# A two-layer attention and expert kernel on eight cores: idle TensorE products placed anew, late gates carried by DMA, weight bounding moved to GpSimd, the last root taken in pairs

## The chip, the cores and the metric

One Trainium2 chip, all eight of its cores. Every core runs the same program on its own order of the 32 batches. The time is the device time of one execution, which is that of the slowest core, in microseconds (us).

A core has a matrix engine (PE, TensorE) whose products land in PSUM (eight banks of 128 partitions by 512 floats), a vector engine (DVE), a scalar engine (ACT), GpSimd (POOL), a queue engine (SP), and 16 DMA engines. They run in parallel and wait for each other by semaphores.

## The reference, cut to what matters

`x` and `ctx` are [32, 128, 128].

```
x = x + attention0(layernorm(x), ctx)          # 16 heads of 8, with biases
x = x + ffn0(layernorm(x))                     # quantised, see below
x = x + attention1(layernorm(x), ctx)          # masked
x = x + moe1(layernorm(x))                     # 16 experts, top 4, and a shared one

def act_quant(x, c):  s = sigmoid(c) * max(abs(x)) / 127;  return clip(round(x / s), -128, 127) * s
def weight_quant(w):  s = max(abs(w), axis=1) / 127;       return clip(round(w / s), -128, 127) * s
def ffn0(x):
    xq = act_quant(x, clip_x)                  # the maximum is over all 32 batches
    h  = silu(xq @ weight_quant(w_gate).T) * (xq @ weight_quant(w_up).T)
    return act_quant(h, clip_down) @ weight_quant(w_down).T
def moe1(x):
    logits = x @ gate_w.T;  sel = top4(logits + expert_bias)
    g = softmax(logits[sel]) put back at sel, zero elsewhere      # [tokens, 16]
    return sum(g[:, e] * swiglu(x, w1[e], w3[e], w2[e])) + swiglu(x, sw1, sw3, sw2)
```

Both maxima of `ffn0` need all batches, so every core computes attention 0 and the gate and up products for all 32 batches. From the down product on it goes on with its own four batches (512 tokens).

## The kernel before

The program has four blocks, one after another: `layer(0)`, `ffn()`, `layer(1)`, `moe()`. Between two blocks all engines meet; each engine then runs its own list in the order in which the code stands. There is no scheduler.

**`layer(0)`** steps through `s` from -12 to 37. At a step a batch has its scores made (`scores`), an earlier one its exponentials (`scores_T`, `probs`), one more its product with V, and the batches `s - 5` and `s - 6` are normalised and added to `X` (`normalise`, `residual`, `stats_out`, `moments_out`). In the last steps DVE also quantises the FFN weights: `ffn_weights_vector` returns twelve `weight_steps`, two of which run at the end of each step from 31 on. `round_tiles` and `round_down` scale and round the weights in `WR` and `WDR`, and `clip_tiles` (L1130) and `clip_down` (L1133) subtract the rounding constant and bound the result. PE then turns the weights round (`ffn_weights_tensor`) and runs `WARM_LAST` = 13 idle products.

GpSimd normalises finished chunks of four batches (`normalise_out`, L426 to L434). For the last chunk DVE does it: `begin_root` copies mean and variance, `part_power` on GpSimd (L154) raises the variance to -0.5, `finish_root` on DVE (L160 to L164) makes one Newton step, and `normalise_last` scales the batches (L995) and takes their largest value (L999). It takes three batches first (`EARLY`), then the last one (`FINAL`), both after the last step. `chunk_max(6)` (L914) runs at step 36.

**`ffn()`** passes eight chunks of 512 tokens through gate and up products, SiLU and product, and maxima. After the last chunk PE waits for the maximum of all: `whole_amax` (L1356, L1358) turns and spreads it, `warm(WARM_DOWN)` runs 7 idle products, then come the twelve down products (L1402) and `WARM_AFTER_DOWN` = 11 idle products. `warm(n)` (L1069) multiplies a matrix of ones by itself n times; a 32-bit product stands as two records in the trace. Its result is read by nobody; it keeps PE at work.

**`layer(1)`** does the same attention for the own four batches, and begins with idle products and the turning of `XN` (L664).

**`moe()`** makes products in pairs of 16-bit parts: each 32-bit product is three 16-bit ones (`split_product`, L1527). For expert `j`, PE makes gate and up products (`gate_up`, six products), ACT the SiLU (L1627) and DVE their product `HU` (L1695). PE spreads the gates of expert `j` over all partitions (`spread_gates`, L1578: one product of the selector `SEL[:, j, :]` with the turned gates `GT`, into a PSUM bank), and DVE multiplies `HU` by that bank (`gate`, L1704, giving `HE`). ACT makes the 16-bit upper part `HH` (L1637), GpSimd the lower part `HLE` (`make_low`, L1521; DVE does it for experts 15 and 16), and PE the down product (`down_mm`, three products into one bank for all experts). Expert 16 is the shared one and has no gate. The gates come from the router: PE turns them (L1603) into bank 7, and ACT copies them to `GT` (L1654). `HE`, `HH`, `HLE` have four slots, so `gate(j)` waits for `make_low(j - 4)`.

## Time and profile before

| | us |
|---|---|
| median of three runs | 297.78 (297.09 to 297.93) |
| the profiled execution, whole | 299.12 |
| its span on the slowest core (core 5) | 297.3 |
| spans of the eight cores | 291.5 to 297.3 |
| PE / DVE / ACT / POOL busy, core 5 | 266.4 / 234.6 / 192.5 / 155.2 |

The profile is that of core 5. About 1.8 us of the time lie outside its span. The blocks on core 5: attention 0 to 176.8, the FFN to 219.8, attention 1 to 252.9, the experts to 297.3. "Granted clock" is the share of full speed (2.4 GHz) that TensorE was given; 0.50 is 1.2 GHz.

### The profile page before, as it was taken

What the parts mean: (1) busy time and instruction counts of PE and PEld (TensorE: products, weight loads), DVE (VectorE), ACT (ScalarE), POOL (GpSimd) and SP (SyncE); (2) the same over time, 40 slices, a digit from 0 to 9 for tenths busy, and PEclk for the clock granted to TensorE, in tenths of its full rate; (3) what the DMA queues carried; (4) which work ended last, traced back from release to release, by engine and by line L of the source; (5) the groups of instructions that cost most, each with busy time, mean ns of one, the idle gap of its engine ahead of it and who ended that gap; (6) DMA issues with size and microseconds to landing.
All of it is one profiled execution on the core that took longest, in us unless ns stands there. A gap on an engine that the chain in (4) does not pass through costs nothing. (4 is left out here: it accounts for less than half of the span.)

```text
span 297.3 us, 7000 instructions; the slowest of 8 cores (291.5 to 297.3 us)
## 1 busy us (share of the span) xinstructions
PE 266.4 (90%) x2428; PEld 166.0 (56%) x2428; DVE 234.6 (79%) x573; ACT 192.5 (65%) x404; POOL 155.2 (52%) x213
## 2 busy tenths in 40 slices
PE   8897989799999999999998877664779899999995
PEld 8763556566657566666655664221763367644442
DVE  4698799769999999999997974999669525688663
ACT  6327877667778788788776548997213573556553
POOL 8167818028879697897680413555027001206771
PEclk9999999989999999999997999999599999999999
DMA  7655665825285745646320000000003000000000
GB/s 161 188 129 126 192 172 147 208 71 152 85 210 142 194 140 130 174 134 181 107 57 1 3 2 0 1 0 0 2 1 106 5 0 2 3 0 0 0 3 35
DMA packets 26005, 24.27 MB, mean 82 GB/s; under 512 B 4145, under 2 KB 23794, under 8 KB 25970
## 3 DMA queue, kind: packets, MB, share of 16 engines
q1 hardware_dynamic: 21072, 18.91, 23.0%
q0 software_dynamic: 1008, 3.34, 4.9%
q10 hardware_dynamic: 3890, 1.57, 2.2%
q8 instruction: 20, 0.33, 0.5%
q14 instruction: 15, 0.12, 0.2%
HBM read 16.33 MB, written 7.34 MB: 80 GB/s over the span
## 5 line engine op out<-in xcount | busy, mean ns | idle before, releaser
L765 ACT ACTIVATE PT<-PS 128x512 f32<-128x512 f32 x144 | 82.6, 600 | 15.4 <-PE PS L588 13.7
L893 DVE TENSOR_REDUCE M<-PS 128x8 bf16<-128x1024 f32 x72 | 87.1, 1215 | 6.4 <-PE PS L569 5.7
L588 PE MATMUL PS<-QDW,KPB 97*128 97x512 f16 x144 | 55.2, 392 | 4.8 <-DMA QDW<-MT 2.8
L615 PE MATMUL PS<-PT,VR 128*25 128x128 f32 x1152 | 40.6, 282 | 0.0
L1069 PE MATMUL PS<-onesf 128*128 128x128 f32 x212 | 33.7, 312 | 3.1 <-PEq L1231 2.0
L1069 PEld LDWEIGHTS PS<-onesf 128*128 128x128 f32 x212 | 30.4, 222 | 5.1 <-issue 3.9
L615 PEld LDWEIGHTS PS<-PT,VR 128*25 128x25 f32 x1152 | 30.7, 106 | 2.4 <-issue 1.7
L569 PE MATMUL PS<-KD,HL 32*128 32x512 f16 x144 | 27.9, 385 | 1.3 <-ACT HL L741 0.8
L1521 POOL TENSOR_TENSOR HLE<-HE,HH 128x512 f16<-128x512 f32 x15 | 17.3, 1159 | 19.2 <-ACT HH L1637 19.0
L588 PEld LDWEIGHTS PS<-QDW,KPB 97*128 97x128 f16 x144 | 13.5, 97 | 24.4 <-issue 18.2
L426 POOL TENSOR_TENSOR NWT<-MV,CONST 128x4 f32<-128x4 f32 x14 | 2.8, 197 | 45.1 <-DVE KD L872 25.5
L784 ACT COPY OT<-PS 128x256 f32<-128x256 f32 x36 | 13.4, 372 | 17.2 <-PE PS L615 17.2
L154 POOL TENSOR_TENSOR RSTD<-VAR,CONST 128x3 f32<-128x3 f32 (+2 forms) x5 | 3.9, 774 | 39.4 <-DVE VAR L149 38.4
L881 DVE RECIPROCAL REC<-PS 128x16 f32<-128x16 f32 x36 | 9.1, 252 | 16.8 <-PE PS L627 16.4
L627 PEld LDWEIGHTS PS<-packed,OT 128*128 128x128 f32 x144 | 19.4, 194 | 3.6 <-ACT OT L784 1.0
L627 PE MATMUL PS<-packed,OT 128*128 128x72 f32 x144 | 20.8, 266 | 0.2 <-ACT OT L784 0.2
L741 ACT ACTIVATE HL<-PS,packed 128x512 f16<-128x512 f32 x17 | 11.7, 687 | 8.9 <-PE PS L536 5.3
L1436 ACT ACTIVATE SL<-PS,SWX 128x512 f32<-128x512 f32 (+1 forms) x24 | 16.7, 764 | 0.0
L1382 PE MATMUL PS<-XQ,WGT 128*128 128x512 bf16 (+1 forms) x24 | 9.5, 397 | 7.2 <-ACT XQ L1427 3.6
L569 PEld LDWEIGHTS PS<-KD,HL 32*128 32x128 f16 x144 | 6.8, 91 | 16.2 <-issue 6.6
L642 PE MATMUL PS<-packed,OF 128*128 128x128 f32 x72 | 14.7, 286 | 0.4 <-ACT OF L789 0.4
L1695 DVE TENSOR_TENSOR HU<-PS,SLE 128x512 f32<-128x512 f32 x17 | 11.5, 688 | 4.4 <-PE PS L1527 4.2
(227 smaller groups left out, 598.5 us busy)
## 6 DMA issues: line engine op xcount, KB each, us to landing
k_scratch<-HL SPq DMA_DIRECT2D x27, 128.0 KB, 3.3
q_scratch<-HL SPq DMA_DIRECT2D x27, 128.0 KB, 3.6
KPB<-k_scratch SPq DMA_DIRECT2D x9, 384.0 KB
QDW<-q_scratch SPq DMA_DIRECT2D x36, 96.0 KB
CX<-in_ctxT SPq DMA_DIRECT2D x9, 256.0 KB, 6.0
X<-in_x SPq DMA_DIRECT2D x6, 256.0 KB, 4.2
w_raw<-in_w POOLq DMA_DIRECT2D x6, 256.0 KB, 5.2
w_raw<-in_w POOLq DMA_DIRECT2D x3, 320.0 KB, 3.9
```

The source lines that it names most:

```text
L569: ins = nc.tensor.matmul(bank[at + k], HL[rows, u, q_hi, tok], KD[rows, u, :, tok], start=first, stop=True, tile_position=(rows.start, 0))
L588: nc.tensor.matmul(bank[2 + g % 2], KP[u][0:MROW + 1, g, tok], QD[u][0:MROW + 1, g, :, tok], start=first, stop=True).then_inc(st_mm, 1)
L615: ins = nc.tensor.matmul(bank[4][32 * c:32 * c + VS, half * S:(half + 1) * S], values[:, start:start + VS], PT[:, b % 2, n // HG, n % HG * ...
L627: ins = nc.tensor.matmul(bank[6][:, half * NP * VW:(half + 1) * NP * VW], OT[:, b % 2, half * S:(half + 1) * S], used_rows, start=True, st ...
L642: nc.tensor.matmul(bank[7][:, S:S + D], OF[:, b % 2, :], WO[:, L, :], start=True, stop=True).then_inc(proj, 1)
L741: ins = nc.scalar.activation(HL[:, u, part, :], src, ACT.Identity, bias=bqk[:, weights, bias:bias + 1])
L765: nc.scalar.activation(PT[:, b % 2, g, :], bank[2 + g % 2], ACT.Exp, scale=SCALE).then_inc(exped, 1)
L784: nc.scalar.copy(OT[:, b % 2, :], bank[4][:, 0:2 * S]).then_inc(ot_kept, 1)
L893: nc.vector.tensor_reduce(M[:, b % 2, 2 * HG * half:2 * HG * (half + 1)], PS[:, at:at + 1024].rearrange("p (h t) -> p h t", t=S), AX.X, AL ...
L1069: nc.tensor.matmul(at, onesf[:, :], onesf[:, :], start=True, stop=True)
L1436: nc.scalar.activation(SL[0:rows, m % RING, :], bank[m % 2][0:rows, :], ACT.Silu, scale=SWX[0:rows, i:i + 1]).then_inc(silu, 1)
L1521: return engine.tensor_tensor(HL[:, j % SLOTS, :], hidden(j), HH[:, j % SLOTS, :], ALU.subtract)
```

## The change

It has four parts.

1. **Idle products.** `WARM_MAXIMA` = 15 new ones between the last gate and up product and the maximum of the FFN; `WARM_AFTER_DOWN` goes from 11 to 17, `WARM_LAST` from 13 to 10.
2. **Gates by DMA.** `spread_gates` remains for experts 0 to 5. For 6 to 15, one product with `SEL[:, :, 0]` leaves the sixteen gate rows in bank 7, ACT copies them to `GROWS`, SP stores them in DRAM (32 KB), waits, and issues five loads, each of two rows to all 128 partitions (512 KB), into memory that attention used (`QDW`, `KPB`). `gate(j)` reads its row there and waits for the load.
3. **Bounding on GpSimd.** `clip_tiles` and `clip_down` leave DVE; `ffn_weights_pool` does them after GpSimd's last `normalise_out`. DVE's list of weight steps has ten entries, so `diagonal` and the two sigmoid steps come a place or two earlier.
4. **The last root in pairs.** In layer 0, `EARLY0` has batches 28 and 29 and `FINAL0` has 30 and 31. The root of the first pair begins at step 35, and the pair is normalised at step 36, ahead of `residual(31)`. `chunk_max(6)` moves from step 36 to 35.

```
-        WARM_START, WARM_FILL, WARM_LAST, WARM_FFN, WARM_DOWN, WARM_L1, WARM_MOE = 20, 3, 13, 7, 7, 4, 5
-        WARM_AFTER_DOWN, WARM_STEP, WARM_TAIL, WARM_HEAD = 11, 1, 2, 2
+        WARM_START, WARM_FILL, WARM_LAST, WARM_FFN, WARM_DOWN, WARM_L1, WARM_MOE = 20, 3, 10, 7, 7, 4, 5
+        WARM_AFTER_DOWN, WARM_STEP, WARM_TAIL, WARM_HEAD = 17, 1, 2, 2
+        WARM_MAXIMA = 15
...
+                            ffn_weights_pool(pool)
+                            part_power(pool, EARLY0, early_root0)
+                            part_power(pool, FINAL0, final_root0)
...
+                            if first and o - 2 == nb - 2:
+                                normalise_last(EARLY0, early_root0)
+                            if o - 2 == nb - (3 if first else 2):
+                                dve.wait_ge(agg1, o - 1)
+                                begin_root(MV1, nb - OB, EARLY0 if first else EARLY, early_root0 if first else early_root)
...
-                                    if s == min(4 * c + CB + TL + 6, LAST - 2):
+                                    if s == min(4 * c + CB + TL + 6, LAST - 3):
...
+                            largest_of(EARLY0, chunks - 1)
+                            normalise_last(FINAL0, final_root0)
+                            largest_of(FINAL0, chunks)
...
+        def ffn_weights_pool(pool):
+
+            pool.wait_ge(chain, ROUNDED_STEPS)
+            nc.gpsimd.tensor_scalar(WR[:, :, :], WR[:, :, :], MAGIC, QMAX, ALU.subtract, ALU.min).then_inc(quantised, 1)
+            nc.gpsimd.tensor_scalar(WDR[:, :], WDR[:, :], MAGIC, QMAX, ALU.subtract, ALU.min).then_inc(quantised, 1)
...
+                        warm(WARM_MAXIMA)
                         for m in range(NC * NI - RING, NC * NI):
...
+            FIRST_ROW, ROWS_AT_ONCE = 6, 2
+            ROW_LOADS = (E - FIRST_ROW) // ROWS_AT_ONCE
...
+                        pe.wait_ge(g_kept, 1)
+                        pe.wait_ge(padded_gates, 2)
+                        nc.tensor.matmul(rbank[0:E, :], SEL[:, :, 0], GT[:, :], start=True, stop=True).then_inc(rows_mm, 1)
...
-                            if j != SHARED:
+                            if j < FIRST_ROW:
                                 spread_gates(j)
...
+                        act.wait_ge(rows_mm, ROWS_MM)
+                        nc.scalar.copy(GROWS[:, :], rbank[0:E, :]).then_inc(rows_kept, 1)
...
+                        sp.wait_ge(rows_kept, ROWS_KEPT)
+                        sp.dma_start(g_scratch, GROWS[:, :]).then_inc(rows_stored, 16)
+                        sp.wait_ge(rows_stored, ROWS_MOVED)
+                        for n in range(ROW_LOADS):
+                            first = FIRST_ROW + n * ROWS_AT_ONCE
+                            rows = g_scratch[first:first + ROWS_AT_ONCE, :].rearrange("e t -> (e t)")
+                            sp.dma_start(row_pair(n), rows.partition_broadcast(P)).then_inc(row_in[n], 16)
...
-                            dve.wait_ge(spread, j + 1)
-                            nc.vector.tensor_tensor(HE[:, j % SLOTS, :], HU[:, j % RING, :], gbanks[j % 2][:, :],
+                            if j < FIRST_ROW:
+                                dve.wait_ge(spread, j + 1)
+                                gate_of_all = gbanks[j % 2][:, :]
+                            else:
+                                dve.wait_ge(row_in[(j - FIRST_ROW) // ROWS_AT_ONCE], ROWS_MOVED)
+                                gate_of_all = gate_row(j)
+                            nc.vector.tensor_tensor(HE[:, j % SLOTS, :], HU[:, j % RING, :], gate_of_all,
```

In the order of PE's program, the place in `moe()` where the gates have been made. Before (`XHR` and `XLR` are the parts of the input, `GT` the turned gates):

```order
L1603 MATMUL PS<-identh,GG 32x128 [waits half_identity,gates]
L1603 MATMUL PS<-identh,GG 32x128 x3
L1527 MATMUL PS<-XHR,experts_hi 128x512 [waits e_silu]
L1527 MATMUL PS<-XLR,experts_hi 128x512
L1527 MATMUL PS<-XHR,experts_lo 128x512
L1527 MATMUL PS<-XHR,experts_hi 128x512 [waits e_product]
L1527 MATMUL PS<-XLR,experts_hi 128x512
L1527 MATMUL PS<-XHR,experts_lo 128x512
L1578 MATMUL PS<-GT,SEL 128x512 [waits gates_padded,gates_kept]
```

After:

```order
L1630 MATMUL PS<-identh,GG 32x128 [waits half_identity,gates]
L1630 MATMUL PS<-identh,GG 32x128 x3
L1635 MATMUL PS<-GT,SEL 16x512 [waits gates_padded,gates_kept]
L1554 MATMUL PS<-XHR,experts_hi 128x512 [waits e_silu]
L1554 MATMUL PS<-XLR,experts_hi 128x512
L1554 MATMUL PS<-XHR,experts_lo 128x512
L1554 MATMUL PS<-XHR,experts_hi 128x512 [waits e_product]
L1554 MATMUL PS<-XLR,experts_hi 128x512
L1554 MATMUL PS<-XHR,experts_lo 128x512
L1605 MATMUL PS<-GT,SEL 128x512 [waits gates_padded,gates_kept]
```

The product that makes the rows, and its wait for `gates_kept`, now stand ahead of the six products of `gate_up(7)`, where the wait stood behind them.

PE again, at the end of the FFN, before (`AMX` holds the maxima, `HQ` the quantised hidden values):

```order
L1356 MATMUL PS<-packed,AMX 1x128 [waits up_last_kept,silu_done,hidden_made,h_amax_part]
L1358 MATMUL PS<-AMX,onesf 128x1 [waits amax_of_row]
L1069 MATMUL PS<-onesf 128x128 x7
L1402 MATMUL PS<-WDT,HQ 128x128 [waits h_dve_integers]
L1402 MATMUL PS<-WDT,HQ 128x128 x3
L1402 MATMUL PS<-WDT,HQ 128x128 [waits h_integers]
L1402 MATMUL PS<-WDT,HQ 128x128 x3
L1402 MATMUL PS<-WDT,HQ 128x128 [waits h_dve_integers]
L1402 MATMUL PS<-WDT,HQ 128x128 x3
L1069 MATMUL PS<-onesf 128x128 x11
```

After:

```order
L1077 MATMUL PS<-onesf 128x128 x15
L1365 MATMUL PS<-packed,AMX 1x128 [waits up_last_kept,silu_done,hidden_made,h_amax_part]
L1367 MATMUL PS<-AMX,onesf 128x1 [waits amax_of_row]
L1077 MATMUL PS<-onesf 128x128 x7
L1412 MATMUL PS<-WDT,HQ 128x128 [waits h_dve_integers]
L1412 MATMUL PS<-WDT,HQ 128x128 x3
L1412 MATMUL PS<-WDT,HQ 128x128 [waits h_integers]
L1412 MATMUL PS<-WDT,HQ 128x128 x3
L1412 MATMUL PS<-WDT,HQ 128x128 [waits h_dve_integers]
L1412 MATMUL PS<-WDT,HQ 128x128 x3
L1077 MATMUL PS<-onesf 128x128 x17
```

Fifteen idle products now stand ahead of the maximum and seventeen instead of eleven behind the down products.

DVE at the end of layer 0, before, from the normalising of the last batch on: batch 31 is normalised at L881, `residual(31)` is the second L901.

```order
L881 RECIPROCAL REC<-PS 128x16
L883 TENSOR_TENSOR OQ<-PS,REC 128x128
L901 TENSOR_TENSOR X<-PS,X 128x128
L905 BN_STATS STATS<-X 128x6
L909 BN_AGGR MV<-STATS 128x2
L148 COPY MEAN<-MV 128x3
L149 TENSOR_SCALAR VAR<-MV 128x3
L1140 TENSOR_SCALAR SIG<-SIG 128x2
L1144 RECIPROCAL SIG<-SIG 128x2
L914 TENSOR_REDUCE CMX<-X 128x1
L901 TENSOR_TENSOR X<-PS,X 128x128
```

After, the same place (line numbers are shifted by three; L884 is L881, L904 is L901):

```order
L917 TENSOR_REDUCE CMX<-X 128x1
L884 RECIPROCAL REC<-PS 128x16
L886 TENSOR_TENSOR OQ<-PS,REC 128x128
L904 TENSOR_TENSOR X<-PS,X 128x128
L908 BN_STATS STATS<-X 128x6
L912 BN_AGGR MV<-STATS 128x2
L160 TENSOR_TENSOR NWS<-RSTD 128x2
L162 SCALAR_TENSOR_TENSOR NWS<-NWS,VAR 128x2
L164 SCALAR_TENSOR_TENSOR RSTD<-NWS,RSTD 128x2
L923 TENSOR_SCALAR X<-X,MEAN,RSTD 128x128 x2
L904 TENSOR_TENSOR X<-PS,X 128x128
```

The largest of chunk 6 (L917) now stands ahead of the normalising of batch 31, and the pair's root and scaling (L160 to L923) ahead of `residual(31)`, the last L904.

## Rows read from the trace of the kernel before

**Rows 1.** Spans and granted clock of the cores, cores 2 and 5.
```profile
core 2: 295.7 us, clock 0.971
...
core 5: 297.3 us, clock 0.977
```

**Rows 2.** Chain that ended last, in the experts: start us, us, what.
```profile
266.33 0.33 PE PS L1603 x4
...
269.78 0.22 PE PS L1578
...
289.64 4.55 PE PS L1527 x21
```

**Rows 3.** ACT's timeline: start us, us, line, operation, out<-in, shapes, count, idle before.
```profile
266.69 0.57 ACT L1654 CAST GT<-PS 32x512 f16<-32x512 f32 x1 [0.42 <-PE PS L1603]
```

**Rows 4.** DVE's groups by form, the gate products: busy, mean ns, idle before.
```profile
L1704 DVE TENSOR_TENSOR HE<-HU,PS 128x512 f32<-128x512 f32 x16 | 10.9, 685 | 3.4 <-PE PS L1578 3.4
```

**Rows 5.** GpSimd's timeline in the experts.
```profile
276.08 2.33 POOL L1521 TENSOR_TENSOR HLE<-HE,HH 128x512 f16<-128x512 f32 x2 [0.28 <-ACT HH L1637]
...
290.33 1.16 POOL L1521 TENSOR_TENSOR HLE<-HE,HH 128x512 f16<-128x512 f32 x1 [0.69 <-ACT HH L1637]
```

**Rows 6.** GpSimd's timeline late in layer 0.
```profile
165.59 1.04 POOL L433 TENSOR_TENSOR X<-X,MV 128x512 f32<-128x512 f32 x1
...
171.65 0.85 POOL L154 TENSOR_TENSOR RSTD<-VAR,CONST 128x3 f32<-128x3 f32 x1 [3.90 <-DVE VAR L149]
173.49 0.55 POOL L154 TENSOR_TENSOR RSTD<-VAR,CONST 128x1 f32<-128x1 f32 x1 [0.99 <-DVE VAR L149]
```

**Rows 7.** DVE's timeline late in layer 0.
```profile
165.72 1.11 DVE L1126 TENSOR_SCALAR WDR<-WDR,ISW 128x352 f32<-128x352 f32 x1
...
169.31 0.31 DVE L1133 TENSOR_SCALAR WDR<-WDR 128x352 f32<-128x352 f32 x1
...
172.34 0.28 DVE L901 TENSOR_TENSOR X<-PS,X 128x128 f32<-128x128 f32 x1
...
175.29 0.15 DVE L160 TENSOR_TENSOR NWS<-RSTD 128x1 f32<-128x1 f32 x1
...
176.24 0.29 DVE L999 TENSOR_REDUCE CMX<-X 128x1 f32<-128x128 f32 x1
```

**Rows 8.** PE's timeline around the end of the FFN.
```profile
204.64 0.38 PE L1386 MATMUL PS<-XQ,WGT 128*96 128x512 bf16 x1
209.60 0.37 PE L1356 MATMUL PS<-packed,AMX 128*1 128x128 f32 x1 [4.58 <-DVE AMX L1294]
...
210.85 3.36 PE L1069 MATMUL PS<-onesf 128*128 128x128 f32 x14
214.00 1.49 PE L1402 MATMUL PS<-WDT,HQ 128*128 128x128 bf16 x12
...
220.06 1.13 PE L1069 MATMUL PS<-onesf 128*128 128x128 f32 x8 [1.95 <-PEq L1231]
...
252.94 1.13 PE L1587 MATMUL PS<-packed,X 128*128 128x128 f32 x8 [0.55 <-PEq L327]
```

**Rows 9.** DVE's timeline at the FFN's maximum.
```profile
208.89 0.18 DVE L1292 TENSOR_REDUCE CMS<-CM 128x3 f32<-128x24 f32 x1
```

**Rows 10.** Busy time and granted clock (before last) in one stretch, core 5.
```profile
210.00:212.00 2.00, 1.66 (x7) 1.65 (x8) 1.10 (x5) 0.27 (x1) 0.00 (x0) 0.50 0.04 8
```

**Rows 11.** The same for core 2, early in attention 1.
```profile
219.00:222.00 3.00, 2.78 (x9) 1.83 (x8) 0.49 (x2) 1.38 (x5) 2.91 (x3) 0.50 0.00 0
```

**Rows 12.** Core 2, line L1292: durations ns, first to last start.
```profile
L1292 DVE TENSOR_REDUCE CMS<-CM x1: 177/177/177, 206.3 to 206.3; 128x3 f32<-128x24 f32 x1
```

**Rows 13.** Core 2, line L1587: durations ns, first to last start.
```profile
L1587 PE MATMUL PS<-packed,X x8: 275/275/348, 251.3 to 252.2; 128*128 128x128 f32 x8
```

**Rows 14.** DMA issues: KB each, median us to landing.
```profile
outT<-YT ACTq DMA_DIRECT2D x1, 256.0 KB, 2.1
```

**Rows 15.** Core 5, one early microsecond: last columns DMA share and GB/s.
```profile
3.00:4.00 1.00, 1.00 (x7) 1.00 (x6) 0.00 (x0) 0.99 (x3) 1.00 (x1) 1.00 1.13 328
```

More of the change, by code:

```diff
@@ L915, in chunk_max, with normalise_last, largest_of @@
                                                     apply_absolute_value=True)
+                        def normalise_last(batches, root_step):
+                            finish_root(dve, batches, root_step)
+                            for j in range(batches.start, batches.stop):
+                                ins = nc.vector.tensor_scalar(X[:, nb - CB + j, :], X[:, nb - CB + j, :], MEAN[:, j:j + 1],
+                                                              RSTD[:, j:j + 1], ALU.subtract, ALU.mult)
+                            ins.then_inc(xn1, 1)
+                        def largest_of(batches, column):
+                            dve.wait_ge(xn1, column + 1)
+                            nc.vector.tensor_reduce(CMX[:, column:column + 1],
+                                                    X[:, nb - CB + batches.start:nb - CB + batches.stop, :], AX.XY, ALU.max,
+                                                    apply_absolute_value=True)
                         weight_steps = ffn_weights_vector(dve) if first else []
@@ L968, in _ @@
                                 moments_out(o - 2)
-                            if o - 2 == nb - 2:
-                                dve.wait_ge(agg1, nb - 1)
-                                begin_root(MV1, nb - OB, EARLY, early_root0 if first else early_root)
+                            if first and o - 2 == nb - 2:
[3 more added lines that the diff above has]
+                                begin_root(MV1, nb - OB, EARLY0 if first else EARLY, early_root0 if first else early_root)
                             if o - 2 == nb - 1:
                                 dve.wait_ge(agg1, nb)
-                                begin_root(MV1, nb - OB, FINAL, final_root0 if first else final_root)
+                                begin_root(MV1, nb - OB, FINAL0 if first else FINAL, final_root0 if first else final_root)
                             for c in range(chunks + 1 if first else 0):
@@ L990, in _ @@
                                 weight_step()
-                            def normalise_last(batches, root_step, column):
-                                finish_root(dve, batches, root_step)
-                                for j in range(batches.start, batches.stop):
-                                    ins = nc.vector.tensor_scalar(X[:, nb - CB + j, :], X[:, nb - CB + j, :], MEAN[:, j:j + 1],
-                                                                  RSTD[:, j:j + 1], ALU.subtract, ALU.mult)
-                                ins.then_inc(xn1, 1)
-                                dve.wait_ge(xn1, column + 1)
-                                nc.vector.tensor_reduce(CMX[:, column:column + 1],
-                                                        X[:, nb - CB + batches.start:nb - CB + batches.stop, :], AX.XY, ALU.max,
-                                                        apply_absolute_value=True)
-                            normalise_last(EARLY, early_root0, chunks - 1)
-                            normalise_last(FINAL, final_root0, chunks)
+                            largest_of(EARLY0, chunks - 1)
+                            normalise_last(FINAL0, final_root0)
+                            largest_of(FINAL0, chunks)
         SIG = sb("SIG", [P, 2])
@@ L1503, in moe, with row_pair, gate_row @@
                 ident_made, padded_gates = sem("half_identity"), sem("gates_padded")
+                rows_mm, rows_kept = biases_mm, biases_made
+                rows_stored, row_in = x_in[ROW_LOADS], x_in[0:ROW_LOADS]
+                ROWS_MM, ROWS_KEPT, ROWS_MOVED = 2, 2, 32
+                GROWS = osb("GROWS", [E, TOK])
+                row_parts = [QDW[:, 0, :], QDW[:, 1, :], KPB[:, :, :, :].rearrange("p u g t -> p (u g t)").bitcast(F32)]
+                def row_pair(n):
+                    part, pair = divmod(n, 2)
+                    return row_parts[part][:, pair * ROWS_AT_ONCE * TOK:(pair + 1) * ROWS_AT_ONCE * TOK]
+                def gate_row(j):
+                    n, place = divmod(j - FIRST_ROW, ROWS_AT_ONCE)
+                    return row_pair(n)[:, place * TOK:(place + 1) * TOK]
                 full = [P, OB, E]
@@ L1663, in _ @@
                         act.wait_ge(stored, 16)
+                    @block.sync
+                    def _(sp):
+                        sp.wait_ge(rows_kept, ROWS_KEPT)
[5 more added lines that the diff above has]
+                            sp.dma_start(row_pair(n), rows.partition_broadcast(P)).then_inc(row_in[n], 16)
                     @block.gpsimd
```

14 lines of the change are left out of this document (5 added, 9 removed).

## The prediction, written before the changed kernel was run

> **What bounds the kernel now.** I read the spans of the cores first, then the chain that ended last, then each engine's timeline around the places that the change touches. Core 5 ends at 297.3 us, core 2 at 295.7 [rows 1], and the execution took 299.12 us, so 1.8 us lie outside the span. Core 5 was some 4 us behind the others before the FFN; the median of 297.78 us stands for a slowest span of about 296.0, close to core 2's. I therefore sum on a core like core 2 and set the result against the median.
>
> The chain holds nothing but PE from 252.9 us to 294.2. In the experts PE issues a 512-column product every 4.55/21 = 0.217 us without a gap [rows 2]. There the kernel is bound by the number of products, and the nearest other engine is GpSimd: 1.16 us for a lower part [rows 5], against two experts' 14 products, 14 x 0.217 = 3.03 us, which is 1.52 us an expert.
>
> Between the last gate and up product, started at 204.64, and the first product of attention 1 at 220.06, DVE, ACT and PE hand one value to each other [rows 8], and PE's clock is at 0.50 [rows 10], which is 1.2 GHz: PE had done nothing for 4.58 us before the product at 209.60.
>
> **Part 1, the gates.** Ten spreading products go, one comes: the bare difference is -9 x 0.217 = -1.95 us on the path. But the new product waits for the copy of the gates, and gate_up(7) stands behind it. The turning ends at 266.33 + 0.33 = 266.66 [rows 2], the copy at 266.69 + 0.57 = 267.26 [rows 3]. PE used this time for gate_up(7) and will now stand idle for 0.65 us. Uncontended the sum is -1.95 + 0.65 = -1.3 us; ACT's extra copy of some 0.57 us comes before SiLU 7 and costs at most 0.1 us. I take -1.2.
>
> That holds only if something else does not become the bound. PE's pace would be 12 products for two experts, 1.30 us each. GpSimd's 1.16 us still fits in that. What changes beside it is DVE's multiplication: its 16 runs took 0.685 us each with one operand in PSUM [rows 4], beside GpSimd's work, and neither disturbed the other. From expert 6 on both operands are in SBUF. Late in layer 0 there is a pair of rows on what DVE does beside GpSimd with SBUF alone: the scaling of WDR started at 165.72 and took 1.11 us, while GpSimd's 128x512 operation ran from 165.59 to 166.63; the same shape took 0.31 us at 169.31 with GpSimd idle [rows 6, 7]. DVE stood still until GpSimd was done, and ended 166.83 - 166.63 = 0.20 us after it, so 0.11 us of its 0.31 had been prepared in the wait. No row shows a product of two SBUF tensors of this size beside GpSimd. The bounds are thus: no exclusion at all, or full exclusion.
>
> Under exclusion each of the experts 6 to 14 needs, one after the other, GpSimd's 1.16 us (or 0.96 where its fixed part is prepared meanwhile) and DVE's 0.69 - 0.11 = 0.58 us: 1.54 to 1.74 us, 1.64 in the middle. Lower part 5 ended at 276.08 + 1.16 = 277.24 [rows 5], and moves by the 0.65 us of the wait and what ACT's copy adds, 0.95 in all, to 278.2. Nine turns of 1.64 us put lower part 14 at 292.95, where it ended at 290.33 + 1.16 = 291.49. Behind it stand the last nine down products and the drain, 9 x 0.217 + 0.17 = 2.1 us: PE ends at 295.05 instead of 294.19. That is +0.85 us; with 1.54 it is 0.0 and with 1.74 +1.75. The nearest row is the pair above, a whole DVE operation held back, so I take exclusion and **+0.8 us**.
>
> The Trainium skill bears on this (SBUF — State Buffer, section "Who interferes with whom"): a DVE instruction with two SBUF inputs contends with a GpSimd instruction that reads SBUF, and the one that issues second waits for the whole of the other. The rows on WDR agree for an operation with one input, and no row here shows two. By that rule the price is the +0.8 above, without it -1.2.
>
> The loads: the copy of the rows ends near 268.4. The 256 KB output landed in 2.1 us [rows 14]. If the 32 KB store needs as much, and the first 512 KB load 2.1 us and its bytes, 1.6 us at the 328 GB/s of an early microsecond [rows 15], the first pair lies ready at 274.2, and each further pair 1.6 us later. gate(6) wants it at about 276.3 and each further pair follows after 2.6 us at least. So the loads are hidden, at a price of 0.
>
> **Part 2, idle products.** At half clock seven of them took 3.36 us, 0.48 each [rows 8], so 0.24 at full clock. Fifteen fill 205.0 to 208.6, the gap before the maximum shrinks from 4.58 to 1.0 us, and the clock should stay up. Then the two small steps of the maximum lose 0.23 us, and the seven idle products end in 1.7 instead of 3.36 us, so that the down products no longer wait for them but for DVE's last integers. They were ready at 214.32 and will be at 214.1; four products behind them and the drain end at 214.55 instead of 215.49. Gain **0.93 us**, if the clock holds. It fails where two shorter pauses in a row still lower it, so I take 0.65 for the slowest core.
>
> With 17 instead of 11 behind the down products, 17 x 0.24 = 4.1 us, PE works until 218.65 and rests some 0.5 us before attention 1, not 1.95 [rows 8]. They end before GpSimd's root, so they delay nothing. On core 5 the clock did not fall a second time, on core 2 it stood at 0.50 from 219 to 222 [rows 11]. From the maximum to the first product of the experts core 2 took 251.3 - 206.3 = 45.0 us [rows 12, 13], core 5 252.94 - 208.89 = 44.05 [rows 8, 9]. The second fall is worth **0.95 us**. Five cores of eight (0 to 4) had it, so the slowest of eight will nearly always be one of them.
>
> **Part 3 and 4, the end of layer 0.** From the start of GpSimd's last root, 173.49, to the end of the last maximum, 176.24 + 0.29 = 176.53, 3.04 us pass: root, three batches, one more root and one batch, all on DVE [rows 6, 7]. After, with one pair behind it: GpSimd's root for two, between 0.55 and 0.85, say 0.7; the Newton step 175.29 to 175.86, 0.57; two batches 0.6; the maximum of 256 columns about 0.42; with a wait 2.35 us, so -0.7. The pair that went ahead (Newton step 0.57, two batches 0.6) and the earlier chunk_max(6) stand before residual(31), where the two bounding steps (0.31 and up to 1.3) went away but had been hidden. residual(31) started at 172.34 and will start some 0.35 us later. Net **-0.35 us**; bounds -0.7 and +0.1. The bounding on GpSimd lies between 167.8 and 169.2, where it was idle, and PE turns the weights only after the last projection. The three idle products fewer end before DVE does: they cost nothing unless the clock falls at the start of the FFN more often.
>
> **The sum** on a core like core 2: -0.35 - 0.65 - 0.95 + 0.8 = -1.15 us. 297.78 - 1.15 = **296.6 us**, 0.4% faster.
>
> **The rivals.**
> - *No exclusion.* DVE and GpSimd run side by side as they do with one operand in PSUM [rows 4, 5]. For it speaks that no row has two SBUF inputs beside GpSimd; against it the pair on WDR. The experts give -1.2: 297.78 - 0.35 - 0.65 - 0.95 - 1.2 = 294.6 us. With both falls of the clock gone in full it is 294.3.
> - *The row loads come late* (the slower side). 128 partitions read the same 4 KB of DRAM, on all cores at a time, and no row shows such a load. The pairs are wanted 2.6 us apart, 512 KB in that time are 200 GB/s; below this they fall behind one by one. At 130 GB/s, 4 us a pair, the first is there at 276.6, the fifth at 292.6, where gate(14) would want it at 287.9: DVE waits 4.7 us, and PE with it. -1.95 - 1.2 + 4.7 = +1.55: 299.3 us. It decides from about 180 GB/s down.
> - *The idle products do not hold the clock.* It falls as before, a little later, and exclusion costs its 0.8: 297.78 - 0.35 + 0.8 = 298.2 us. Against it: pauses of 0.5 to 1.2 us elsewhere, as at 252 us [rows 8], left it up on core 5.
> - *The change does not do what it says*: PE issues ten products fewer whatever happens, so this can be only the previous rival.
>
> **How the numbers follow.** A measurement of this kernel can tell 0.3%, 0.9 us, from no change. Exclusion with the clock held: 0.54 (of which faster 0.34, within 0.17, slower 0.03, as its price runs from 0.0 to 1.75). No exclusion: 0.28, faster. Loads late: 0.08, slower. Clock not held: 0.10, within 0.06, slower 0.04. Faster 0.62, same 0.23, slower 0.15. The range from 294.2 takes in the second case in full; 298.5 above takes in exclusion at its dear end and most of the third; what is left out is the loads and the tail.
>
> **What would show it.** The multiplications of experts 6 to 15 in DVE's rows: 0.69 us each without exclusion, many over 1 us with it, or GpSimd's over 1.16. PE's chain in the experts unbroken, or with pauses ended by GpSimd's lower parts. A wait on DVE that a load ends: the third case. The granted clock at the maximum and early in attention 1: 1.00 on most cores. From the start of the scaling of WDR to the end of layer 0's last maximum it was 176.53 - 165.72 = 10.8 us [rows 7], and should be about 10.45. I am wrong if the stage from the FFN's maximum to the experts does not shrink by over 1 us on the slowest core, or if the experts change by more than -1.5 or +2.

## The result and the profile after

The kernel before took 297.9 us in these runs, the changed one 300.7 us (medians of four): ratio 1.0115, 95% interval 1.0078 to 1.0151. It is slower by 1%, where 296.6 us had been forecast. In some executions the cores of one die show a lower granted clock and the time is some per cent longer (324.1 us in one of the four before); every ratio leaves these out, so it need not be the quotient of the medians. The profiled execution of the changed kernel took 299.9 us, 1.8 us of it outside the slowest span. First the spans of the cores after, which answer to [rows 1]:

```profile
core 0: 298.1 us, clock 0.971
...
core 3: 298.1 us, clock 0.970
core 4: 295.0 us, clock 0.994
```

A core's span is cut here at four instructions: the scaling of WDR, the FFN's first maximum, its last maximum (lines L1126, L1272, L1292 before), and the first product of the experts. Mean of eight cores, in us, from the timelines:

| | to WDR's scaling | end of layer 0 | FFN | to the experts | experts | span |
|---|---|---|---|---|---|---|
| before | 160.9 | 11.4 | 32.6 | 44.6 | 44.4 | 293.8 |
| after | 160.8 | 12.2 | 34.6 | 44.0 | 45.0 | 296.6 |

The means differ by 2.8 us, about the measured 1%. The sum had forecast -0.35 for the end of layer 0, nothing for the FFN, -1.6 from there to the experts and +0.8 in them; measured are +0.8, +2.0, -0.6 and +0.6. The largest loss, the one in the FFN, had no term at all. On single cores: seven of eight took 34.0 to 35.2 us in the FFN after, core 4 took 32.0. Before, five took 32.1 and three 33.4. How many cores lose there differs between executions: two others of the changed kernel had mean spans of 296.5 and 294.9 us, and in the second four of eight cores had a clock of 0.993 or 0.994, as core 4 here.

**End of layer 0.** GpSimd's timeline after, core 3 (start us, us, engine, line, operation), in place of [rows 6]:

```profile
163.18 1.04 POOL L436 TENSOR_TENSOR X<-X,NWT 128x512 f32<-128x512 f32 x1
164.32 2.80 POOL L1155 TENSOR_SCALAR WR<-WR 128x768 f32<-128x768 f32 x1
167.19 1.39 POOL L1156 TENSOR_SCALAR WDR<-WDR 128x352 f32<-128x352 f32 x1
168.66 0.72 POOL L154 TENSOR_TENSOR RSTD<-VAR,CONST 128x2 f32<-128x2 f32 x1
```

and VectorE's, in place of [rows 7]:

```profile
162.19 1.11 DVE L1134 TENSOR_SCALAR WDR<-WDR,ISW 128x352 f32<-128x352 f32 x1
...
165.65 0.16 DVE L149 TENSOR_SCALAR VAR<-MV 128x2 f32<-128x2 f32 x1
...
169.41 0.16 DVE L160 TENSOR_TENSOR NWS<-RSTD 128x2 f32<-128x2 f32 x1 [1.51 <-POOL RSTD L154]
...
170.52 0.28 DVE L904 TENSOR_TENSOR X<-PS,X 128x128 f32<-128x128 f32 x1
...
174.40 0.16 DVE L1281 TENSOR_REDUCE AMX<-CMX 128x1 f32<-128x9 f32 x1 [0.32 <-PEq L329]
```

What GpSimd now does in 2.80 + 1.39 us had taken VectorE, on core 3 before, 0.31 us for WDR, as in [rows 7], and for WR

```profile
159.73 1.30 DVE L1130 TENSOR_SCALAR WR<-WR 128x768 f32<-128x768 f32 x1
```

The variance of the first pair is there at 165.81, but GpSimd is bounding weights until 168.58. Its root starts 2.85 us late, DVE stands 1.51 us, and the last residual (L904), whose product PE had started at 168.15, stands behind it until 170.52. PE's timeline shows what follows, where before 0.95 us stood:

```profile
169.91 2.40 PE L1077 MATMUL PS<-onesf 128*128 128x128 f32 x20
174.61 0.37 PE L1365 MATMUL PS<-packed,AMX 128*1 128x128 f32 x1 [2.30 <-DVE AMX L1281]
```

Of the 1.35 us by which this pause grew, the three idle products fewer are 0.7 us and the later maximum the rest.

**FFN.** Busy time of PE, PEld (its weight loads), DVE, ACT and POOL, and granted clock (third figure from the end) in one stretch at its start, core 3:

```profile
176.00:184.00 8.00, 7.31 (x29) 5.44 (x28) 2.73 (x8) 4.48 (x8) 1.22 (x2) 0.50 0.00 0
```

and core 4, the one that kept its 32 us:

```profile
176.00:184.00 8.00, 6.34 (x39) 3.97 (x39) 3.89 (x9) 7.14 (x15) 2.54 (x4) 1.00 0.00 0
```

At 0.50, which is 1.2 GHz, PE was busy 7.31 us of 8 for 29 records, at 1.00 6.34 us for 39: the half clock makes PE the bound, and ACT falls from 7.14 to 4.48 us. It lasted 10.2 us on six cores and 6.8 us on core 1.

**From the FFN's maximum to the experts.** The pause ahead of the last maximum shrank nearly as forecast (to 1.24 us, forecast 1.0), compare [rows 8], core 3:

```profile
205.77 3.29 PE L1077 MATMUL PS<-onesf 128*128 128x128 f32 x28
210.30 0.27 PE L1365 MATMUL PS<-packed,AMX 128*1 128x128 f32 x1 [1.24 <-DVE AMX L1303]
```

Five cores took 43.2 to 43.5 us from there to the experts instead of 44 to 45, three (0, 5 and 6) had 44.8 to 44.9. The clock was not held, though: 1.7 to 2.9 us behind the maximum it fell on all eight cores, for 3.4 us on the five and for 6.8 us on the three. Before it had been down for 6.8 us on all eight and for 3.4 us more, early in attention 1, on five; this second fall is gone everywhere. Core 3:

```profile
212.00:215.00 3.00, 2.61 (x18) 2.21 (x17) 2.47 (x7) 1.97 (x3) 0.00 (x0) 0.52 0.00 0
```

On the three cores the seventeen idle products behind the down products ran mostly at half clock and held attention 1 up. PE on core 0, then on core 3:

```profile
214.11 5.84 PE L1077 MATMUL PS<-onesf 128*128 128x128 f32 x34
220.25 1.13 PE L1077 MATMUL PS<-onesf 128*128 128x128 f32 x8 [0.30 <-PEq L1240]
...
215.49 4.06 PE L1077 MATMUL PS<-onesf 128*128 128x128 f32 x34
220.25 1.13 PE L1077 MATMUL PS<-onesf 128*128 128x128 f32 x8 [0.71 <-PEq L1240]
```

On core 0 GpSimd's root ended at 218.52, and the next block began only when PE had left its idle products, at 220.25. VectorE stood 2.82 us there, on core 3 1.44 us: the difference is the 1.4 us between the two groups of cores.

**Experts.** DVE's groups by form after, core 3 (busy, mean ns of one), in place of [rows 4]:

```profile
L1751 DVE TENSOR_TENSOR HE<-HU,QDW 128x512 f32<-128x512 f32 x8 | 9.4, 1205 | 0.1
L1751 DVE TENSOR_TENSOR HE<-HU,PS 128x512 f32<-128x512 f32 x6 | 4.0, 681 | 2.4 <-PE PS L1605 2.4
L1751 DVE TENSOR_TENSOR HE<-HU,KPB 128x512 f32<-128x512 f32 x2 | 2.6, 1348 | 0.0
```

GpSimd's timeline, in place of [rows 5]:

```profile
277.34 15.41 POOL L1548 TENSOR_TENSOR HLE<-HE,HH 128x512 f16<-128x512 f32 x10 [0.29 <-ACT HH L1667]
```

and PE's, which is no longer unbroken as in [rows 2]:

```profile
291.24 0.39 PE L1554 MATMUL PS<-HH,experts_hi 128*128 128x512 f16 x1 [0.38 <-POOL HLE L1548]
...
292.81 0.39 PE L1554 MATMUL PS<-HH,experts_hi 128*128 128x512 f16 x1 [0.75 <-POOL HLE L1548]
```

A product with two SBUF operands takes 1.2 to 1.35 us instead of 0.68, GpSimd works without a pause for 15.41 us, 1.54 us for each of ten experts, and PE waits for it at the end.

### The profile page after: what moved, and what is told of

It is laid out like the page before. It is cut to its first block and busy times, and to the rows that moved or that the text cites. A ratio compares the mean times of both kernels' runs of the same rounds, so it can differ in the third digit from the quotient of the medians.

```text
span 298.1 us, 7055 instructions; the slowest of 8 cores (294.9 to 298.1 us)
## 1 busy us (share of the span) xinstructions
PE 270.3 (91%) x2450; PEld 169.7 (57%) x2455; DVE 238.5 (80%) x571; ACT 192.9 (65%) x405; POOL 163.2 (55%) x215
## 5 line engine op out<-in xcount | busy, mean ns | idle before, releaser
L591 PE MATMUL PS<-QDW,KPB 97*128 97x512 f16 x144 | 54.3, 386 | 1.4 <-DMA QDW<-MT 0.8
L1077 PE MATMUL PS<-onesf 128*128 128x128 f32 x248 | 39.5, 315 | 1.4 <-DVE onesf L1065 1.1
L618 PE MATMUL PS<-PT,VR 128*25 128x128 f32 x1152 | 38.9, 274 | 0.0
L1077 PEld LDWEIGHTS PS<-onesf 128*128 128x128 f32 x248 | 36.0, 226 | 3.6 <-issue 2.3
L618 PEld LDWEIGHTS PS<-PT,VR 128*25 128x25 f32 x1152 | 29.4, 103 | 2.4 <-issue 1.7
L1548 POOL TENSOR_TENSOR HLE<-HE,HH 128x512 f16<-128x512 f32 x15 | 21.2, 1437 | 16.4 <-ACT HH L1667 16.4
L154 POOL TENSOR_TENSOR RSTD<-VAR,CONST 128x2 f32<-128x2 f32 (+3 forms) x5 | 3.9, 772 | 36.4 <-DVE VAR L149 35.4
L884 DVE RECIPROCAL REC<-PS 128x16 f32<-128x16 f32 x36 | 9.1, 253 | 14.8 <-PE PS L630 14.3
L1667 ACT CAST HH<-HE 128x512 f16<-128x512 f32 x16 | 9.9, 617 | 9.0 <-DVE HE L1751 8.9
L429 POOL TENSOR_TENSOR NWT<-NWT,CONST 128x4 f32<-128x4 f32 x14 | 14.4, 1026 | 1.1
```

The source lines that it names most:

```text
L429: link(nc.gpsimd.tensor_tensor(r, v, CONST[:, 1, :], ALU.pow))
L591: nc.tensor.matmul(bank[2 + g % 2], KP[u][0:MROW + 1, g, tok], QD[u][0:MROW + 1, g, :, tok], start=first, stop=True).then_inc(st_mm, 1)
L618: ins = nc.tensor.matmul(bank[4][32 * c:32 * c + VS, half * S:(half + 1) * S], values[:, start:start + VS], PT[:, b % 2, n // HG, n % HG * ...
L1077: nc.tensor.matmul(at, onesf[:, :], onesf[:, :], start=True, stop=True)
L1548: return engine.tensor_tensor(HL[:, j % SLOTS, :], hidden(j), HH[:, j % SLOTS, :], ALU.subtract)
```

## The experiments

Ratios are to the kernel before, timed on the same chip in the same hours (it took 297.1, 297.2 and 296.9 us in the three sets). Stage times are those of the profiled execution, cut as above. "Before" in a diff's heading means that the kernel before was edited.

**Each part alone.** The idle products (before, edited):

```
-        WARM_AFTER_DOWN, WARM_STEP, WARM_TAIL, WARM_HEAD = 11, 1, 2, 2
+        WARM_AFTER_DOWN, WARM_STEP, WARM_TAIL, WARM_HEAD = 17, 1, 2, 2
+        WARM_MAXIMA = 15
...
+                        warm(WARM_MAXIMA)
```

> The kernel before with 15 idle products ahead of the FFN's last maximum and 17 instead of 11 behind the down products, nothing else. Theory A (the loss is in the end of layer 0 and in the pause there): the FFN keeps its 32.1 to 33.4 us, and from its last maximum to the first product of the experts 43.5 us stand instead of 45.0; time 297.8 - 1.4 = 296.4 us (295.6 to 297.2). Theory B (idle products cost clock elsewhere): the FFN goes to 35 us, and the time is 299.5 us or more.

Measured: 0.998 (0.9945 to 1.0015). FFN 32.0 to 32.1 us on all cores, and 43.1 to 43.6 to the experts. Core 0 had its last maximum at 202.15 us. Its clock behind the maximum, against [rows 10], and early in attention 1, against [rows 11]:

```profile
205.00:209.00 4.00, 2.82 (x30) 2.46 (x29) 3.28 (x8) 1.66 (x3) 0.00 (x0) 1.00 0.00 0
213.00:216.00 3.00, 3.00 (x19) 1.99 (x18) 1.41 (x5) 1.52 (x4) 1.71 (x3) 1.00 0.01 3
```

So the added idle products do not cost clock in the FFN. They held it to the experts on four cores; on the other four it still fell for 3.4 us behind the maximum, at a price of 0.1 to 0.4 us. Yet the ratio is 0.2%, not 0.5%, and its interval takes in no change.

The gates alone (the change's hunks for them, from FIRST_ROW to g_scratch):

> The kernel before with the gates of experts 6 to 15 brought by DMA, nothing else. Theory A (DVE's product of two SBUF operands and GpSimd's lower parts take turns): the experts take 45.0 instead of 44.4 us, GpSimd's ten last lower parts run unbroken in 15.4 us, and the time is 297.8 + 0.6 = 298.4 us (298.1 to 298.8). Rival (the 0.6 us of the changed kernel come from other parts, such as a late start): the experts 43.2 us and the time 296.6. The FFN and layer 0 as in the kernel before.

Measured: 1.0013 (0.9971 to 1.0055); experts 44.9 to 45.1 us on every core, GpSimd unbroken (core 2):

```profile
271.58 15.42 POOL L1538 TENSOR_TENSOR HLE<-HE,HH 128x512 f16<-128x512 f32 x10 [0.27 <-ACT HH L1657]
```

The end of layer 0 alone (bounding by GpSimd, pairs, 10 idle products):

> The kernel before with the end of layer 0 as the change has it (weights bounded by GpSimd, last roots in pairs, 10 instead of 13 idle products there), nothing else. Theory A: the scaling of WDR to the FFN's first maximum takes 12.2 instead of 11.1-11.3 us, PE rests 2.30 us before the maximum's product, the clock falls at the start of the FFN and the FFN takes 35 us on most cores: 297.8 + 0.9 + 2.5 = 301.2 us (300.3 to 302.0). Theory B (the clock's fall comes of the idle products added in the FFN): FFN 32.1 to 33.4 us, time 298.7 us.

Measured: 1.006 (1.0031 to 1.0089), 298.7 us; 12.2 us at the end of layer 0 on all eight cores. The FFN took 33.2 to 35.2 us on four of the six cores with a pause of 2.30 us, and 32.0 and 32.1 on the two whose pause was 0.81 and 0.88. Stage and clock are as theory A has them, but fewer cores fell than in the changed kernel, and the time lies near B's figure. This run alone does not decide between the two; the run of the idle products above and the next one do. The ratios of the three parts multiply to 1.005, not 1.0115. Their joined noise just takes in the gap; whether the parts cost more together than apart is not shown.

**The pause.** The changed kernel with six more idle products at the end of layer 0:

```
-        WARM_START, WARM_FILL, WARM_LAST, WARM_FFN, WARM_DOWN, WARM_L1, WARM_MOE = 20, 3, 10, 7, 7, 4, 5
+        WARM_START, WARM_FILL, WARM_LAST, WARM_FFN, WARM_DOWN, WARM_L1, WARM_MOE = 20, 3, 16, 7, 7, 4, 5
```

> The changed kernel with 16 instead of 10 idle products behind the turning of the FFN weights, nothing else. Theory A (the pause lowers the clock): in the changed kernel PE rests 2.30 us before the product of the FFN's first maximum, in the kernel before 0.95 us; six products at 0.24 us fill it down to about 0.9 us. Then the clock stays at 1.00 at the start of the FFN on most cores, the stretch from the FFN's first maximum (L1281) to its last (L1301) goes back from 35.1 to 32.1-33.4 us, and the time is 300.7 - 2.5 = 298.2 us (297.5 to 298.9). Theory B (the added idle products themselves, 15 and 6 more of them, cost clock elsewhere in the FFN, whatever the pause): the stretch stays near 35 us and the time at 300.7. Either way the end of layer 0, 12.2 us from the scaling of WDR to the FFN's first maximum, stays as it is, and so do the experts at 45.0 us.

Measured: 1.0016 (0.9991 to 1.0042), so 1.0% under the changed kernel, whose ratio is from another set of runs. FFN 32.0 to 34.1, mean 32.9 instead of 34.6. The pause was 0.97 us on six cores, and on four of these the clock fell all the same, for 3.4 to 6.8 us: theory A's "most cores" was missed, its time was not. The same stretch as above, core 0, one that kept its clock:

```profile
176.00:184.00 8.00, 6.34 (x39) 3.98 (x39) 3.88 (x9) 7.13 (x15) 2.52 (x4) 1.00 0.00 0
```

Six products on an engine that was waiting anyway give back nearly the whole loss. The other way round, three fewer in the kernel before (WARM_LAST from 13 to 10):

> The kernel before with 10 instead of 13 idle products behind the turning of the FFN weights, nothing else. Theory (the pause decides): the pause grows from 0.95 to about 1.65 us, between the 0.95 that left the clock up on most cores and the 2.30 that let it fall on most: a fall on some cores, FFN 33 to 35 us there, time 297.1 + 0 to 2 us. Rival (only 2.30 us and more matter): FFN at 32.1 to 33.4 us, time 297.1. The end of layer 0 at 11.3 us by both.

Measured: 1.005 (1.0014 to 1.0086); pause 1.62 us, FFN above 33 us on four of the seven cores that had it (three of 33.4, one of 35.1), with no other instruction changed. The time of a kernel can thus depend on 0.7 us of idle products that end before anything needs them. All profiled executions of this case together, cores by the pause ahead of the FFN's first maximum:

| pause, us | cores | FFN above 32.5 us |
|---|---|---|
| 0.52 to 0.54 | 49 | 0 |
| 0.94 to 0.97 | 33 | 7 |
| 1.13 to 1.20 | 7 | 3 |
| 1.62 to 1.63 | 7 | 4 |
| 2.30 to 2.31 | 14 | 11 |

(Two cores had 0.81 and 0.88, both 32.0 to 32.1.) The pause is not all of it: of the seven in the second row three are from the kernel before and four from the run with sixteen idle products, and none from the 20 cores of three other runs with the same pause.

**Bounding or pairs?** The bounding moved to GpSimd alone (before, with the two clip steps out of VectorE's list and this line ahead of both roots):

```
+                            ffn_weights_pool(pool)
                             part_power(pool, EARLY, early_root0)
```

> The kernel before with the FFN weights bounded by GpSimd ahead of its two roots; roots of three batches and one, 13 idle products and all else as before. Theory (GpSimd's bounding, 2.80 + 1.39 us, keeps the root waiting): the root whose variance is ready some 5.6 us after the scaling of WDR starts only after the bounding, some 8.4 us after it, so that the first of the two last maxima and all behind it come 1.7 us later: from the scaling of WDR to the FFN's first maximum 13.0 instead of 11.3 us, pause of PE 2.6 instead of 0.95 us, the clock falls at the start of the FFN on some of the cores. Time 297.1 + 1.7 + up to 3 = 299 to 301 us. Rival (it is the new order of the roots that costs): 11.3 us as before and the time 297.1.

Measured: 0.9966 (0.9934 to 0.9998), end of layer 0 at 11.1 us where the clock stayed up. The theory is refuted: the bounding alone costs nothing. That it gains is not shown, as the interval ends just under 1. The pause was 0.52 us on all cores and the FFN 32.0 to 32.1, but on five cores the clock fell within the end of layer 0 (12.5 to 12.7 us). The root does start right behind the bounding (core 3):

```profile
163.39 2.80 POOL L1148 TENSOR_SCALAR WR<-WR 128x768 f32<-128x768 f32 x1
166.27 1.38 POOL L1149 TENSOR_SCALAR WDR<-WDR 128x352 f32<-128x352 f32 x1
167.73 1.56 POOL L154 TENSOR_TENSOR RSTD<-VAR,CONST 128x3 f32<-128x3 f32 x2
```

but VectorE asks for it only after the last residual, at 168.65, when it is ready, and has lost 1.6 us of clipping. From the scaling of WDR to the end of its last maximum VectorE took 10.59 us (core 3) instead of 10.8 to 11.0, and the next block waits for the last idle product of PE instead. My expectation had put the wait ahead of the residual, where only the changed kernel has it.

The pairs alone, VectorE bounding the weights:

> The kernel before with the last roots in pairs (two batches and two) and the first pair normalised earlier; the weights are bounded by VectorE, and 13 idle products follow, as before. Theory: without GpSimd's bounding ahead of the root this part gives what was forecast, 0.35 us: from the scaling of WDR to the FFN's first maximum 10.9 instead of 11.3 us, pause of PE 0.6 us, time 296.8 us. Rival (the order itself costs): 12.2 us and 298 us.

Measured: 1.0024 (0.999 to 1.0057), 11.3 us on six cores, as before. The pairs give nothing: the second root of two batches is waited for (core 0),

```profile
169.98 0.16 DVE L160 TENSOR_TENSOR NWS<-RSTD 128x2 f32<-128x2 f32 x1 [0.49 <-POOL RSTD L154]
```

where the root of one batch had been hidden behind three batches' normalisation. Pairs and idle products together:

> The kernel before with the idle products of the FFN's end (15 and 17) and the roots in pairs, the weights bounded by VectorE, 13 idle products at the end of layer 0, gates spread by PE throughout. Theory (parts add): 0.35 from the pairs and 0.6 to 1.4 us from the idle products, 297.1 - 1.3 = 295.8 us (295.2 to 296.5). Rival (idle products and pairs gain nothing at the slowest core): 297.1.

Measured: 1.0001 (0.996 to 1.0042), inconclusive. Stages as in the runs of the parts, but on six cores the clock fell within the end of layer 0 (12.8 to 14.3 us). Such a fall came on one core or more in 12 of the 14 profiled executions; what sets it off was not tried and stays open.

Bounding by GpSimd and pairs together are the loss at the end of layer 0, which the next run takes apart. The changed kernel with one call moved behind the last residual:

```
-                            if first and o - 2 == nb - 2:
-                                normalise_last(EARLY0, early_root0)
...
+                            normalise_last(EARLY0, early_root0)
                             largest_of(EARLY0, chunks - 1)
```

> The changed kernel, but the first pair of the last four batches is normalised behind the last residual of layer 0 instead of ahead of it; roots in pairs, bounding by GpSimd, 10 idle products and all else as in the change. Theory (it is the pair: VectorE stands at the root that waits for GpSimd's bounding, and the last residual stands behind it): the residual starts 1.9 us earlier, from the scaling of WDR to the FFN's first maximum about 10.9 us instead of 12.2, pause of PE about 1.0 instead of 2.3 us, the FFN at 32.1 to 33.4 instead of 35.1 us on most cores, time 3.5 us under the changed kernel's, so about that of the kernel before (ratio 1.000). Rival (bounding by GpSimd costs wherever the pair stands, or roots for two batches are dear): 12.2 us, FFN 35 us, ratio to the kernel before 1.010.

Measured: 1.0023 (0.9987 to 1.006). End of layer 0 11.04 to 11.07 us on seven cores instead of 12.2, pause 1.13 to 1.20, FFN 32.0 to 33.4. GpSimd still bounds first, and VectorE no longer stands at the root (core 3):

```profile
166.17 0.29 DVE L904 TENSOR_TENSOR X<-PS,X 128x128 f32<-128x128 f32 x1 [0.78 <-PE PS L645]
...
167.18 0.16 DVE L160 TENSOR_TENSOR NWS<-RSTD 128x2 f32<-128x2 f32 x1
```

One call's place, with its consequence for the clock, is worth 0.9% (1.0115 against 1.0023, from different sets of runs).

**The exclusion.** The gates by DMA, but multiplied out of PSUM (gates of experts 6 to 15 left out of the computation):

```
-                                gate_of_all = gate_row(j)
+                                gate_of_all = gbanks[j % 2][:, :]
```

> The kernel before with the gates by DMA, as in the run of the gates alone, stores and loads included, but VectorE multiplies experts 6 to 15 by what still stands in the PSUM bank of expert 4 or 5 instead of by the loaded rows: their gates are left out of the computation, the work is the same. Theory (the two SBUF operands of VectorE and GpSimd's lower parts exclude each other): with one operand in PSUM every product takes 0.69 us, GpSimd's lower parts 1.16 us with pauses, and the experts 43.2 us instead of 45.0 and of the 44.4 before. Rival (stores and loads, or their landing in SBUF, slow GpSimd down): 45.0 us again.

Measured: experts 43.3 us on all cores, 0.9942 (0.9904 to 0.9981). VectorE and GpSimd, core 2:

```profile
L1741 DVE TENSOR_TENSOR HE<-HU,PS 128x512 f32<-128x512 f32 x16 | 10.5, 680 | 2.6 <-PE PS L1595 2.4 <-DMA QDW<-g_scratch 0.2
```

```profile
280.25 2.27 POOL L1538 TENSOR_TENSOR HLE<-HE,HH 128x512 f16<-128x512 f32 x2 [0.31 <-ACT HH L1657]
...
284.78 1.16 POOL L1538 TENSOR_TENSOR HLE<-HE,HH 128x512 f16<-128x512 f32 x1 [0.36 <-ACT HH L1657]
```

With the same loads landing, only the place of one operand differs from the run of the gates alone, and it is worth 1.7 us.

**A version faster than both.** First the idle products with the bounding by GpSimd, roots as before:

> The kernel before with the idle products of the FFN's end (15 and 17) and the weights bounded by GpSimd; roots of three batches and one, gates by PE, 13 idle products at the end of layer 0. Theory (what the two runs of these parts alone gave adds up): 0.6 to 1.4 us from the idle products, 0.2 us where the clock stays up at the end of layer 0 from the bounding: from the scaling of WDR to the FFN's first maximum 11.1 us, FFN 32.1, from its last maximum to the experts 43.3; time 0.9950 of the kernel before (0.992 to 0.998). Rival (the run of the bounding alone was a chance): 0.998 as the idle products alone.

Measured: 0.9977 (0.9943 to 1.0011). Stages as expected (11.1 us on six cores, FFN 32.0 to 32.1, 43.1 to 43.5 to the experts on six), but the time is the rival's, 0.998: the bounding adds nothing that can be told from the idle products alone. The other two cores took 44.8 and 45.3 us to the experts, with the clock down for 6.8 us. Then, on top of it, half of the gates by DMA:

```
+            BY_ROW = (7, 9, 11, 13, 15)
...
+                            if j not in BY_ROW and j != SHARED:
                                 spread_gates(j)
```

> The same kernel as the run before this one, with the gates of experts 7, 9, 11, 13 and 15 brought by DMA, and the product of the rows behind gate_up(7) instead of ahead of it. Theory (exclusion, taken in turns of two): PE gives up five products and gets one, an expert costs it 13 x 0.217 / 2 = 1.41 us, and GpSimd needs 1.16 for one expert and 1.54 for the next, 1.35 on the mean, so that PE stays the bound: experts 44.4 - 0.9 = 43.5 us, and the time 0.9 us under that run's, 0.992 of the kernel before. Rival (GpSimd becomes the bound all the same, as in the change): 44.4 to 45 us and no gain over that run.

Measured: 294.8 us, ratio 0.9948 (0.9913 to 0.9982); experts 43.7 to 43.8 us instead of 44.4, where 43.5 had been expected. It is faster than the kernel before (from the run ahead of it it cannot be told) and, by 0.9948/1.0115, some 1.7% faster than the changed one (the two ratios are from different sets of runs). Core 2, groups of DVE and GpSimd's timeline:

```profile
L1741 DVE TENSOR_TENSOR HE<-HU,QDW 128x512 f32<-128x512 f32 x5 | 4.9, 972 | 0.0
```

```profile
275.37 9.31 POOL L1538 TENSOR_TENSOR HLE<-HE,HH 128x512 f16<-128x512 f32 x7 [1.28 <-ACT HH L1658]
285.14 1.17 POOL L1538 TENSOR_TENSOR HLE<-HE,HH 128x512 f16<-128x512 f32 x1 [0.46 <-ACT HH L1658]
```

GpSimd needs 9.31/7 = 1.33 us an expert, just below PE's 1.41, and PE has no pause in the experts there.

## Why the prediction was wrong, point by point

- **The end of layer 0, -0.35 us, was +0.8 on the mean, +0.9 on most cores: the step that failed first.** I let the bounding lie "between 167.8 and 169.2, where it was idle", 1.4 us, which no row of GpSimd gave. On GpSimd it took 2.80 + 1.39 us, where VectorE had needed 1.30 + 0.31, and ran straight into the root. I had rows for GpSimd on 128x512 (1.04 us) and could have bounded 128x768 + 128x352 from them at 2.3 us, which also ends after the pair's variance. I summed VectorE's own work up to the residual and did not ask what it waits for there.
- **"The three idle products fewer cost nothing unless the clock falls at the start of the FFN more often": +2.0 us on the mean, 2 to 3 on seven cores. This is the step that decided the sign.** The clause named the mechanism and gave it no price and no chance. The rows on three cores with 33.4 us before showed that the FFN's start was already near a fall; its price there, 1.3 us, was a lower bound, since behind a pause of 2.30 us the half clock lasted 10.2 us on most cores and cost 3.1.
- **The idle products, -0.65 and -0.95, were -0.6 together on the mean: half of the mechanism was right.** The second fall went, as forecast. "The clock should stay up" at the maximum was wrong: it fell on all eight cores, for a shorter time on five. "They end before GpSimd's root, so they delay nothing" took full clock for granted: where the half clock lasted 6.8 us, seventeen of them took 5.84 us instead of 4.1 and attention 1 began 1.4 us late, which ate the whole gain. It was so on ten of the 56 profiled cores with the new idle products, each time with 6.8 us at half clock, and on no other. Fewer than seventeen were not tried beside the fifteen. On five cores the stretch shrank to 43.2-43.5 us, over 56 profiled cores with the new idle products the median is 43.4, over 56 without 44.1; I had taken 45.0 as the slowest core's. Alone they measured 0.2%, 0.6 us, since that core is picked by what happened earlier: the start of WDR's scaling varied from 158.6 to 165.7 us between cores and runs, and in eleven of the fourteen profiles the slowest core was one that started it at 162.6 us or later or fell within the end of layer 0.
- **The experts, +0.8 us: +0.6.** Exclusion holds. I had 1.64 us an expert from the pair on WDR, and measured is 1.54, the lower bound: about 0.96 + 0.58, as if each engine prepared its fixed part while the other worked. With 1.54 my own sum gives 0.0, not 0.6: I counted nine turns, and GpSimd made ten unbroken ones, which is 0.4 us, and began them 0.1 us later than I had it. So a turn taken too dear and a turn forgotten nearly cancel, and that +0.8 lies so near is in part luck. PE's wait for the copy of the gates was 0.66 us, forecast 0.65. The rule of the Trainium skill that was cited (SBUF — State Buffer, section "Who interferes with whom") agrees with these rows in that the engines took turns; a turn of 1.54 us is shorter than the two whole instructions, 1.16 + 0.68 = 1.84. The price by the rule was +0.8, without it -1.2, measured +0.6, and -1.1 with one operand in PSUM.
- **The row loads, price 0: right to 0.1 us, but the slack was gone.** The store landed in 1.6 us. The sum had assumed a first pair 3.7 us after its issue; it took 4.1 to 4.3 us on four cores and 6.5 to 6.6 us on the other four (0, 3, 5 and 7), and there the first product that needed it waited 0.1 to 0.4 us. The experts took 44.9 to 45.1 us on these cores and 44.9 to 45.0 on the others. On core 3 the five loads of 512 KB, several in flight, landed 6.5 to 9.3 us after their issue.
- **The rivals.** None of them was the main loss. "The idle products do not hold the clock" came true in part at the end of the FFN, but gave 298.2 us and said nothing of the FFN's start. The test named in advance, over 1 us off the stretch to the experts on the slowest core, failed on core 0 (44.9) and was met on core 3 (43.5), both at 298.1 us; it could not see the FFN.

## What to carry to other kernels

Before moving work to an idle engine, give it that engine's duration and list what the engine must deliver next, and which in-order instruction of the old engine stands at that delivery; here neither move alone had a cost clear of noise, and both together, with the call ahead of the residual, cost 0.9%. Idle products are part of the timing, and take longer where the clock is down: with any edit that lengthens a wait of TensorE or shortens the filler ahead of it, read the pause before the next stage, and price the fall of the clock as a term with a chance, also where it is not in the diff's purpose. Two SBUF operands on VectorE beside GpSimd make the engines take turns, so a spread operand brought by DMA is worth it only while the sum of both engines' times stays below TensorE's pace, as with every second gate here.

## What was not expected of the hardware

- The granted clock at the start of the FFN went with the pause ahead of it without a clear edge: 7 of 33 cores at 0.94 to 0.97 us, 3 of 7 at 1.13 to 1.20, 4 of 7 at 1.62, 11 of 14 at 2.30, none of 49 at 0.52 to 0.54. Cores of one execution, with pauses equal to 0.01 us, differ (core 4 of the changed kernel).
- Once down, it stayed at 0.50 for 3.4 us on the three cores of the kernel before and for 6.8 to 10.2 us in the changed kernel, while PE had 7.31 us of work in 8.
- GpSimd took 2.80 us for subtract and minimum on 128x768, VectorE 1.30 us for the same, part of it beside GpSimd; on 128x352 1.39 against 0.31 us.
- Idle products can hold up a block: the FFN's first maximum waits for PE to leave layer 0, so where the clock fell there for 3.4 us, the turning of the weights and the 13 idle products behind it ended 1.2 to 1.6 us later, and the FFN began as much later; where it fell for 6.8 us, 3.0 us. The seventeen ahead of attention 1 did the same, by 1.4 us, wherever the clock was down for 6.8 us.
